# A graph layer on one core: the normalised rows are written by ScalarE, and the last unit's scatters and reloads are moved to later places

### What does this kernel compute?

```python
# x: 12500 x 128 f32; 400000 edges, sorted by dst
h = relu(layernorm(x))
att = sigmoid(h[src] @ W_att[:d] + h[dst] @ W_att[d:] + b_att)
messages = (h[src] @ W_msg + b_msg) * att
aggregated = segment_sum(messages, dst)
gi, gh = aggregated @ W_ih.T + b_ih, h @ W_hh.T + b_hh      # three gates of 128 each
r, z = sigmoid(i_r + h_r), sigmoid(i_z + h_z)
n = tanh(i_n + r * h_n)
h_new = (1 - z) * n + z * h
out = x + gamma * (h_new - mean(h_new, 0)) * rsqrt(var(h_new, 0) + eps) + beta
```

### What was edited?

In the prologue DVE no longer writes the normalised rows. It makes `shift = -mean * rstd` for the chunk, and ACT writes `rstd * x + shift`, four instructions per chunk, between its square root and what follows in its loop. In the last unit TensorE runs the scatters of the last 10 tiles at steps 13 to 22 where it ran them at steps 0 to 9; the last group is added at step 25 where it was at step 13, which also puts the last gathered GRU job at step 26 where it was at step 18. SyncE waits for the last of the 1480 narrow gates before it issues the reloads. A gate uses a ring of 8: the gate of tile `t` waits for the scatter of tile `t - 8`.

```diff
--- before.py
+++ after.py
@@ -27,6 +27,8 @@
 SETS = SPARSE // SET
 GROUPS = SPARSE // GROUP
 LAST_TILES = 10
+FINAL_AT = 13
+FINAL_ADD = FINAL_AT + LAST_TILES + 2
 WIN = 64
 PAIR = 2
 PAIRS_B = P // PAIR
@@ -67,9 +69,16 @@
     return t if tiles_before(u, s + 1) > t else None
 
 
+def scatter_at(u, s):
+
+    if u == BLOCKS:
+        return SPARSE - LAST_TILES + s - FINAL_AT if FINAL_AT <= s < FINAL_AT + LAST_TILES else None
+    return tile_at(u, s)
+
+
 def groups_before(u, s):
 
-    return GROUPS if u == BLOCKS and s > LAST_TILES + GROUP_LAG else max(0, tiles_before(u, s) - GROUP_LAG - 1) // GROUP
+    return GROUPS if u == BLOCKS and s > FINAL_ADD else max(0, tiles_before(u, s) - GROUP_LAG - 1) // GROUP
 
 
 def groups_needed(j):
@@ -237,6 +246,7 @@
         mv = place(16).rearrange("p (b t s) -> p b t s", b=2, t=TPC)
         std = place(8).rearrange("p (b t) -> p b t", b=2)
         rstd = place(8).rearrange("p (b t) -> p b t", b=2)
+        shift = place(8).rearrange("p (b t) -> p b t", b=2)
         q_at = place(QCOLS)
         q_row = place(QCOLS)
         q_tile = place(QCOLS)
@@ -348,6 +358,7 @@
         mv_done = sem("mv_done")
         std_done = sem("std_done")
         rstd_done = sem("rstd_done")
+        shift_done = sem("shift_done")
         z_done = sem("z_done")
         z_turned = sem("z_turned")
         h_done = sem("h_done")
@@ -630,6 +641,7 @@
             for u in range(UNITS):
                 if u == BLOCKS:
                     sp.wait_ge(block_parts, PARTS * (BLOCKS - 1))
+                    sp.wait_ge(gates_ready, SPARSE)
                     sp.dma_start(part(D0 + P, (BLOCKS - 3) * P), hn_dram[:, P:(BLOCKS - 2) * P]).then_inc(new_back, 16)
                     for c in range(X_EARLY):
                         load_x_again(c)
@@ -858,6 +870,14 @@
                     wait_reuse(act, rstd_done, c - 1)
                     nc.scalar.activation(std[:, c % 2, 0:n], mv[:, c % 2, 0:n, 1], ACT.Sqrt, bias=eps[:, 0:1]
                                          ).then_inc(std_done, 1)
+                if 0 <= c - 1 < CHUNKS:
+                    d, r = c - 1, (c - 1) % 2
+                    act.wait_ge(shift_done, d + 1)
+                    wait_reuse(act, z_turned, d - 1)
+                    for j, n in tiles_of(width_of(d)):
+                        last = nc.scalar.activation(zbuf[0:n, r, j, :], xbuf[0:n, d % 4, j, :], ACT.Identity,
+                                                    bias=shift[0:n, r, j:j + 1], scale=rstd[0:n, r, j:j + 1])
+                    last.then_inc(z_done, 1)
                 if c == 1:
                     for rows, edges in ((src_rows, src), (dst_rows, dst)):
                         act.dma_start(rows.bitcast(I32).rearrange("g (c e) -> g c e", c=2),
@@ -1104,6 +1124,7 @@
                 if c < CHUNKS:
                     tiles, r = tiles_of(width_of(c)), c % 2
                     dve.wait_ge(x_loaded[c % 4], 16 * (c // 4 + (1 if width_of(c) == CHUNK else len(tiles))))
+                    wait_reuse(dve, shift_done, c - 1)
                     for j, n in tiles:
                         last = nc.vector.bn_stats(stats[0:n, r, j, :], xbuf[0:n, c % 4, j, :])
                     last.then_inc(stats_done, 1)
@@ -1114,14 +1135,12 @@
                 if 0 <= c - 1 < CHUNKS:
                     d, r, tiles = c - 1, (c - 1) % 2, tiles_of(width_of(c - 1))
                     dve.wait_ge(std_done, d + 1)
+                    wait_reuse(dve, z_done, d - 1)
                     nc.vector.reciprocal(rstd[:, r, 0:len(tiles)], std[:, r, 0:len(tiles)]).then_inc(rstd_done, 1)
                     dve.wait_ge(rstd_done, d + 1)
-                    wait_reuse(dve, z_turned, d - 1)
-                    for j, n in tiles:
-                        last = nc.vector.tensor_scalar(zbuf[0:n, r, j, :], xbuf[0:n, d % 4, j, :],
-                                                       mv[0:n, r, j, 0:1], rstd[0:n, r, j:j + 1],
-                                                       ALU.subtract, ALU.mult)
-                    last.then_inc(z_done, 1)
+                    nc.vector.scalar_tensor_tensor(out=shift[:, r, 0:len(tiles)], in0=mv[:, r, 0:len(tiles), 0], scalar=-1.0,
+                                                   in1=rstd[:, r, 0:len(tiles)], op0=ALU.mult, op1=ALU.mult
+                                                   ).then_inc(shift_done, 1)
                 if 0 <= c - 3 < CHUNKS:
                     d, r = c - 3, (c - 3) % 2
                     if d == 0:
@@ -1235,7 +1254,7 @@
                         mask(t)
                         if t % GROUP == GROUP_LAG and t > GROUP:
                             add_group(t // GROUP - 1, bases[t // GROUP - 1])
-                    if u == BLOCKS and s == LAST_TILES + GROUP_LAG:
+                    if u == BLOCKS and s == FINAL_ADD:
                         bases = dict(enumerate(group_bases(GROUPS - 1, 1, ENGINE.DVE), GROUPS - 1))
                         add_group(GROUPS - 1, bases[GROUPS - 1])
                     if s == 1 and u > 1:
@@ -1466,7 +1485,7 @@
 
             for u in range(UNITS):
                 for s in range(STEPS_U):
-                    t = tile_at(u, s)
+                    t = scatter_at(u, s)
                     if t is not None:
                         scatter(t)
                     if u < BLOCKS and s % PER_BEAT in (0, 2):
```

### What does the profiler show before the change?

The page is one execution under the profiler, slowest core; times in us unless marked ns, Lnnn a source line. Parts: engine busy times, 40 slices in busy tenths (PEclk is TensorE's granted clock), DMA queues, the critical chain, the costliest instruction groups (busy, mean ns, idle before and its releaser), DMA issues.

```text
span 2285.2 us, 53823 instructions
## 1 busy us (share of the span) xinstructions
PE 2048.5 (90%) x18152; PEld 1986.0 (87%) x18152; DVE 2013.7 (88%) x4410; ACT 1995.9 (87%) x6980; POOL 1679.4 (73%) x1601
## 2 busy tenths in 40 slices
PE   1443899999999999999999999999999999999997
PEld 1433799999999999999999999999999999999996
DVE  3874899998999999999999999999999999999984
ACT  0347899999999999999999999999999999999943
POOL 4476777777777777777777777777777777777760
PEclk9675799999999999999999999999999999999998
DMA  6673222222222322222232222222222222222236
GB/s 115 195 203 93 51 60 59 62 60 61 61 63 60 63 60 61 61 61 61 60 64 61 64 59 63 59 63 58 64 60 62 61 61 61 62 61 62 59 106 228
DMA packets 171126, 171.65 MB, mean 75 GB/s; under 512 B 82824, under 2 KB 135098, under 8 KB 170722
## 3 DMA queue, kind: packets, MB, share of 16 engines
q0 software_dynamic: 50688, 104.63, 20.6%
q1 hardware_dynamic: 114564, 61.63, 10.4%
q10 hardware_dynamic: 5598, 1.93, 0.5%
HBM read 141.39 MB, written 26.66 MB: 74 GB/s over the span
## 4 chain that ended last, share of the span: by engine, by line
ACT 51%; PE 21%; DVE 13%; issue 8%; POOL 4%; DMA 2%; ACTq 1%; SPq 1%; DVEq 0%; POOLq 0%
ACT big L902 40%; PE ps L1443 11%; ACT gate_ring L898 9%; DVE big L1194 5%; PE ps L1428 4%; PE ps L1438 3%; POOL big L765 2%; DVE gate_ring L1178 2%; DVE key_hot L1164 1%; POOL big L759 1%; DVE lo_hot L1157 1%; PE ps L1449 1%; DMA bad_all<-in_dst_dram 1%; PE ps L1450 1%; ACTq L870 1%
## 5 line engine op out<-in xcount | busy, mean ns | idle before, releaser
L774 POOL DMA_INDIRECT row_ring<-node_table,set_idx x1480 | 1567.6, 1059 | 465.7 <-issue 331.3
L902 ACT ACTIVATE big<-set_score,big 128x128 f32<-128x128 f32 x5096 | 1634.0, 395 | 81.3 <-PE ps L1443 81.1
L1443 PE MATMUL ps<-big 128*128 128x128 f32 x10192 | 1446.0, 281 | 0.0
L1443 PEld LDWEIGHTS ps<-big 128*128 128x128 f32 x10192 | 1263.3, 192 | 0.0
L1194 DVE TENSOR_TENSOR big<-ps,big 128x784 f32<-128x784 f32 x832 | 801.6, 963 | 6.5 <-PE ps L1438 5.0
L1428 PE MATMUL ps<-gate_ring,row_ring 128*128 128x64 f32 x2960 | 534.4, 263 | 78.2 <-DVE gate_ring L1178 72.2
L1428 PEld LDWEIGHTS ps<-gate_ring,row_ring 128*128 128x128 f32 x2960 | 453.2, 193 | 125.4 <-DVE gate_ring L1178 110.4
L1178 DVE SCALAR_TENSOR_TENSOR gate_ring<-lane,set_rel,gate_ring 128x64 f32<-128x64 f32 x1480 | 412.5, 279 | 137.0 <-ACT gate_ring L898 131.0
L898 ACT ACTIVATE gate_ring<-set_win,row_ring 128x64 f32<-128x64 f32 x1480 | 493.3, 341 | 35.4 <-DMA row_ring<-node_table,set_idx 34.7
L1438 PE MATMUL ps<-key_hot,lo_hot 128*128 128x196 bf16 x3328 | 425.8, 250 | 29.2 <-DVE key_hot L1164 24.8
L1164 DVE TENSOR_TENSOR key_hot<-lane_key,set_key 128x1568 bf16<-128x1568 bf16 x416 | 402.0, 966 | 0.0
(11 more groups left out here) (124 smaller groups left out, 930.5 us busy)
## 6 DMA issues: line engine op xcount, KB each, us to landing
row_ring<-node_table,set_idx POOLq DMA_INDIRECT x1480
big<-in_x_dram SPq DMA_DIRECT2D x48, 256.0 KB, 5.1
h_blk<-hT_spill SPq DMA_DIRECT2D x97, 64.0 KB
node_table<-big SPq DMA_DIRECT2D x24, 258.0 KB
hT_spill<-big SPq DMA_DIRECT2D x24, 256.0 KB, 5.7
out_dram<-big SPq DMA_DIRECT2D x24, 256.0 KB
set_win<-dst_scores SPq DMA_DIRECT2D x148, 32.0 KB
set_score<-dst_scores SPq DMA_DIRECT2D x52, 64.0 KB, 3.0
```

Of the source, the lines that this page charges most:

```text
L774: nc.gpsimd.indirect_dma_start(row_ring[:, t % ROWS_RING, :], None, table, bass.IndirectOffsetOnAxis(ap=set_idx[:, t // SET % 2, t % SET:t ...
L902: return nc.scalar.activation(a_buf[b % 2][:, h, :], set_score[:, b % 2, :], ACT.Sigmoid, bias=m_all[:, h, D:ROW])
L1443: return nc.tensor.matmul(ps[:, AM_BANK, 0:P], m_all[:, h, 0:D], a_buf[b % 2][:, h, :], start=h == 0, stop=h == HI - 1)
```

### How long did it take before?

| what | value |
|---|---|
| time, median of 3 | 2287.82 us |
| profiled execution: its time / its span | 2286.97 us / 2285.2 us |
| busy over the span: PE, DVE, ACT, POOL | 2048.5, 2013.7, 1995.9, 1679.4 us |
| prologue, 75 to 150 us: busy DVE / ACT / POOL | 70.1 / 22.3 / 53.6 us of 75 |
| PE's waits from 2218 us on, until the last 55 products start | 0.84, 1.70, 0.79, 0.57 us |
| granted clock, 2229 to 2233 us / 2239.2 to 2251.6 us | 0.60 / 1.00 |
| last product of the last block ends | 2251.6 us |
| DMA rate, 2217.9 to 2225.4 us / 2229 to 2233 us | 338 / 383 GB/s |

### Did it help?

Run time stayed within half a per cent, up by 0.3%.

| what | before | after |
|---|---|---|
| time, median | 2285.11 us (33 runs) | 2292.32 us (32 runs) |
| ratio, 95% interval | | 1.003 (1.0024 to 1.0036) |
| profiled execution: its time / its span | 2286.97 / 2285.2 us | 2288.81 / 2287.1 us |
| busy: PE / DVE / ACT / POOL | 2048.5 / 2013.7 / 1995.9 / 1679.4 us | 2048.6 / 1990.9 / 2033.1 / 1678.7 us |

The account below looks back on a forecast made before the run. GpSimd's indirect DMAs were taken to bound the prologue and TensorE the last unit's end; 5.6 us there plus 0.5 us in the prologue made 6, shaded to 5.5: 2293.3 us, range 2286 to 2297.5.

Parts of the forecast that it names:

- The reloads start about 9.4 us later: Last unit: the reloads wait for the last gate, which waits for the scatter at step 14, so they start 9.4 us later.
- `h` arrives 19.6 us behind the first reload: Last unit: the load of h for the last gathered GRU job stands behind the reloads and arrives at about 2246.5 us.
- TensorE is at that job 18.7 us into the unit: Last unit: TensorE reaches the last gathered GRU job at step 26, at 2236.8 us, and stands for about 10 us.
- The low clock after the stall: Last unit: TensorE's products after its wait for h run at a low clock, which adds 2 us.
- The waits of the old order: Last unit: TensorE's earlier waits, 3.9 us, are gone, yet the products still end 5.6 us later.
- The sum, 6 us, shaded to 5.5: Whole kernel: 5.6 us lost in the last unit plus 0.5 us in the prologue; slower had chance 0.6.
- The prologue loses 0.5 us and saves nothing: Prologue: 0.5 us is lost before GpSimd's chain of indirect DMAs starts, and relieving VectorE of 27.8 us saves nothing.
- The strongest way to a faster kernel: Last unit: h comes in time, products end near 2245.4 us and the time is 2282 us; faster had chance 0.1.

### Why was the prediction right?

The kernel became about 7 us slower (2292.32 against 2285.11 us, ratio 1.003). The main cause: in the last unit SyncE holds the reloads until the last narrow gate is ready, and a 42 KB load of `h` that TensorE needs stands behind those reloads in SyncE's program. TensorE stood 9.48 us for it, and ran on at half its clock afterwards. With that load alone moved ahead of the reloads, the changed kernel took 2280.09 us, 0.9974 of the kernel before. With the wait for the last gate alone added to the kernel before, the kernel took 2293.84 us, ratio 1.0034.

The last unit runs from VectorE's copy of the last but one block's sum to that of the last block's, and times below count from the first of these copies. With `h` loaded first it took 27.5 us, with TensorE at full clock from end to end. Before the change it took 33.6 us: 3.9 us of waits, and some 2 us of products at a low clock. After the change it took 40.45 us: 9.48 us of waiting and 3.3 us of low clock.

Point by point:

- **The reloads start about 9.4 us later, since the last gate waits for a scatter at step 14.** Right: 9.4 us after the copy that opens the unit.
- **`h` arrives 19.6 us behind the first reload, 28.4 us into the unit.** 28.3 us was measured, but two slips cancel: 9.4 and 19.6 us add up to 29.0, not 28.4, and from the first reload to a usable `h` it took 18.8 us, not 19.6. That much is luck. With the wait for the last gate alone it took 18.7 us, with the scatters' move alone 20.2 us. `h` comes behind the 6 MB of reloads ahead of it, and shifts with them. The small load issued at 2232.14 us was usable 9 us later; until then the DMA engines moved 313 GB/s, and in the 4.4 us after it 0. The Trainium skill, "DMA: Bandwidth & Descriptors", section "Queues, rings and completion order", says that on each DMA engine a ring's descriptors are consumed in ring order. The trace fits this, though it shows no order within one DMA engine.
- **TensorE is at that job 18.7 us into the unit and stands for about 10 us.** Right: 18.8 us and 9.48 us.
- **The low clock after the stall costs 2 us.** Too small; this is the term that was mis-sized. The job and the 33 products behind it took 2.65 and 9.52 us; with no stall ahead they took 1.30 and 7.57 us. That is 3.3 us. With the wait for the last gate alone, 2.6 us followed a stall of 10.38 us, so the price varies from execution to execution. I scaled the cost from 27 products that had run after a stretch in which TensorE was still busy a third of the time, and left the job itself (1.35 us more) out. After the full stop the clock stood at 0.50 for 6.6 us. The Trainium skill, "TensorE: Matmul & The Clock Gate", section "What's actually happening", puts it that "the default state is throttled, and activity releases the throttle"; the trace agrees with both levels, 0.50 after the stop and 1.00 once TensorE had worked on.
- **The waits of the old order, 3.9 us, go away.** Right in kind. With the scatters moved and the reloads left at the unit's start, the kernel took 2279.55 us, ratio 0.9968, a gain of 7.3 us, and TensorE met no late gate. It is more than the 3.9 us because the low clock of the old order goes too, and probably because late gates cost more in some executions: with the old last unit and the new normalisation one spent 5.9 us on them where the profiled one before spent 3.3. So the change holds a gain of about 7 us, and its other half takes back about twice that.
- **The sum, 6 us, shaded to 5.5.** The last unit grew by 6.9 us in the trace. The difference to 5.6 us is the clock's 1.3 us. By the timed runs the change costs about 7 us, 1.5 us more than forecast. That the forecast time, 2293.3 us, lies only 1 us from the measured 2292.32 is luck in part: it was counted from 2287.82 us, the median of 3 runs, and 33 runs of the kernel before gave 2285.11.
- **The prologue loses 0.5 us and saves nothing.** The loss is right: from the end of VectorE's wait for the edge data to GpSimd's first indirect DMA it took 17.2 us in the three traced kernels where ScalarE normalises and 16.5 us in the three where VectorE does. VectorE's 27.8 us of work became a wait of 32.8 us for TensorE's sums; TensorE's transposes in turn waited 87.6 us for ScalarE's normalised rows, so normalising, transposing and relu now follow each other in one circle. "Saves nothing" is what the timed runs say within their noise: with ScalarE's normalisation alone the ratio was 0.9999 (0.9987 to 1.0011), that is -3.0 to +2.5 us. The traces show a gain that the timed runs do not (see below).
- **The strongest way to a faster kernel, `h` in time because the reloads no longer compete with the gathers.** It did not come, since the competitor of `h` is the reloads themselves. The predicted end, products done 27.3 us into the unit, came once `h` went first: the unit then takes 27.5 us.

What stays open: in the three traces with ScalarE's normalisation the first gather of rows began at 180.8, 183.1 and 184.4 us, in the three without at 185.8, 187.3 and 187.9 us, on average 4.2 us later. Of this, 3.0 us lie ahead of the point where the edge data arrive; in that stretch ScalarE spent 15.41 to 16.07 us issuing the first load of edges where it spent 18.55 to 19.29. GpSimd's chain itself, from its first indirect DMA to that gather, took 103.8 to 104.6 us instead of 105.5 to 107.1, so in the traces "nothing saved" does not hold. The cause of neither was looked into. The timed runs leave no room for a gain of 4 us, so whether these are gains of a typical execution is not settled. The changed kernel with the reloads at the unit's start and everything else kept was not tried.

### What carries over to other kernels?

When a bulk transfer is moved or held back, list what stands behind it in the same issuing engine's program, and ask when each consumer needs it. A small load that the critical engine will want goes ahead of the bulk, whatever the bulk waits for. Two parts of one change can have opposite signs (here -7.3 us for the later scatters and +7.8 us for the wait), so time them one by one before the pair is kept or dropped.

### What did the runs show of the hardware that was not expected?

- A stall costs more than its length: behind the 9.48 us stop came 3.3 us of slow clock (0.50 for 6.6 us, then 1.00), a third on top; behind a stop of 10.38 us, with the wait for the last gate alone, it was 2.6 us.
- The same last unit, instruction for instruction, took 33.6 us in one execution and 36.6 us in another (the kernel before, and the one that differs from it in the normalisation alone). Beside reloads at 338 to 384 GB/s the last indirect gathers were late by an amount that varied, and TensorE waited 3.3 or 5.9 us. In the slower case a gather issued at 2212.01 us let its gate start at 2221.54 us, 9.5 us later. With the reloads held back, the last gather's gate started 2.6 us after its issue. One profiled execution sizes such a collision poorly.
- Writing a normalised 128x128 f32 tile took ScalarE 481 ns and VectorE 362 ns, mean of 98 each. Instructions in a row overlap, so all 98 kept the engines busy for 40.2 and 27.8 us.
